# The second MLP of the last two sequences by single sequences, gelu and exp written back to PSUM, a new order of steps

## The edit

For the second MLP, sequences 2 and 3 form groups of one (H2A, H2B and MOD with 256 columns; the first MLP stays at two), and its last two tiles' products (END) are of sequence 3 alone. For these two sequences cms is added to the residual ahead of MOD, which then starts a fresh sum: that of sequence 2 in one bank of acc, that of sequence 3 over both. The whole gelu and the exp are written back into PSUM in place of SBUF. An up-projection whose row halves take a bank each (wide) is now that of sequence 3 alone. Its turned rows take two banks too, with the full copy on VectorE. Normalised rows of layers 0 and 2 are all computed by VectorE; before, ScalarE computed them, save half of those of sequences 2 and 3 in layer 2. The last layer's centring moves from U to F. D waits for its halves one by one. The lists of order and of who splits which piece are new throughout.

```diff
 CHUNKS = ((0, 1), (2, 3))
+GROUPS = ((0, 1), (2,), (3,))
+WIDE = (3,)
+ROWS_ON = """
+VV N.00 N.01 N.02 N.03 N.20 N.21 N.22 N.23
+"""
...
-H2B.16 H2B.17 F.30 MOD.15 RB.22 END.0 RB.23 Z.20 END.1 Z.21 Z.31 D.22 Z.30 U.22 D.23 N.22 U.23 T.22 N.23
-WARM.8 D.32 T.23 U.32 D.33 F.32 U.33 F.33 WARM.6
+H2A.20 MOD.10 F.30 H2B.13 H2A.15 MOD.11 adp.32 D.31 MOD.12 H2A.17 H2A.16 H2B.14 MOD.13 H2B.15 H2B.16 MOD.14
+H2A.22 H2A.21 H2B.17 Z.20 MOD.15 H2A.25 MOD.16 MOD.17 H2B.20 Z.21 H2B.21 RB.22 H2A.23 U.31 H2A.24 F.31 H2B.22
+D.22 MOD.20 MOD.21 adp.33 U.22 N.22 RB.23 H2B.23 H2B.24 H2B.25 MOD.22 H2A.26 T.22 MOD.23 H2A.27 MOD.24 H2B.26
+H2B.27 D.32 MOD.25 END.0 Z.30 END.1 Z.31 U.32 D.23 U.23 N.23 WARM.8 T.23 F.32 D.33 U.33 F.33
...
             m = hid(0 if kind == "H1" else 1, *i)
-            return [(act["hidden"], 2 * (m + 1))]
+            return [(dve["hidden"], m + 1)]
...
-                    gelu_pair(act_h[:, k % 2, HI, :], act_full[:, k % 2, :], bank("D", i)[:, 0, :],
+                    gelu_pair(act_h[:, k % 2, HI, :], bank("D", i)[:, 1, :], bank("D", i)[:, 0, :],
...
-                    gelu_pair(hidden[:, m % HID_SLOTS, HI, 0:w], hidden_full[:, m % 2, 0:w], src,
+                    gelu_pair(hidden[:, m % HID_SLOTS, HI, 0:w], src, src,
...
-                        a.activation(prob[:, tt, :], bank("S", i)[:, tt, :], ACT.Exp, bias=nmax[:, i, tt:tt + 1],
+                        a.activation(bank("S", i)[:, tt, :], bank("S", i)[:, tt, :], ACT.Exp, bias=nmax[:, i, tt:tt + 1],
...
+                    if wide(i):
+                        for kf in (1, 0):
+                            if kf == 1:
+                                v.wait_ge(pe["T"], k)
+                            else:
+                                v.wait_ge(act["T_hi"], KF * (k - 1) + 1)
+                            v.tensor_scalar(full[:, b % 2, kf, :], turned(i, kf), ev(b, GAMMA[l] + kf),
+                                            bsum[:, b, kf:kf + 1], ALU.mult, ALU.add).then_inc(dve["T_full"], 1)
...
+                    if not carried(i):
+                        for kf in range(KF):
+                            for b in CHUNKS[i]:
+                                v.scalar_tensor_tensor(out=res[:, b, kf, :], in0=acc[:, kf, b % 2 * S:(b % 2 + 1) * S],
+                                                       scalar=rbias[:, kf, b:b + 1], in1=res[:, b, kf, :],
+                                                       op0=ALU.add, op1=ALU.add).then_inc(dve["CE_res"], 1)
...
+                    else:
+                        v.wait_ge(dve["CE_res"], res_count[chunk_of_group[g]])
+                        v.tensor_tensor(z, sums_of(b, kf), z, ALU.add).then_inc(dve["z"], 1)
...
+                    v.wait_ge(s_gb[b % 2], 16 * (b // 2 + 1))
+                    for tt in range(TT):
+                        v.scalar_tensor_tensor(out=res[:, b, tt, :], in0=up(i, tt), scalar=mv[:, n, b, tt, 0:1],
+                                               in1=gb[:, b % 2, 0, :], op0=ALU.subtract, op1=ALU.mult)\
+                            .then_inc(dve["centred"], 1)
```

More of the change, by code:

```diff
@@ L65 @@
 SPLITS = """
[L66 to L70, removed]
+AP mn.0 adp.02 w.5 w.4 w.0 adp.03 w.11 adp.22
+AV x.0 adp.00 x.2 mn.1 w.9 w.3 w.8 adp.31
+PV x.1 mn.3 w.15 w.1 w.10 w.13 w.18 w.19 adp.32
+VP adp.01 x.3 adp.20 w.7 w.17 w.14 adp.21 adp.23 adp.33
+VV mn.2 w.2 w.12 w.16
 """
@@ L84 @@
 BIAS_ON = """
-A RB.00 RB.01 RB.02
-V RB.03 RB.21
+A RB.01 RB.02
+V RB.21
 """
@@ L120 @@
 SPLIT_OF = splitters()
+ROWS_OF = {word: line.split()[0] for line in ROWS_ON.splitlines() for word in line.split()[1:]}
 BIAS_OF = {word: line.split()[0] for line in BIAS_ON.splitlines() for word in line.split()[1:]}
@@ L139, in build, with carried @@
     where = {step: n for n, step in enumerate(ORDER)}
-    LAST = len(CHUNKS) - 1
-    chunk_of = {b: c for c, seqs in enumerate(CHUNKS) for b in seqs}
+    LAST = len(GROUPS) - 1
+    group_of = {b: g for g, seqs in enumerate(GROUPS) for b in seqs}
+    chunk_of_group = [next(c for c, seqs in enumerate(CHUNKS) if set(group) <= set(seqs)) for group in GROUPS]
+    groups_of = [[g for g in range(len(GROUPS)) if chunk_of_group[g] == c] for c in range(len(CHUNKS))]
+    def carried(c):
+        return CHUNKS[c] in GROUPS
     def wide(i):
-        return i[0] != 0 and i[1] in CHUNKS[LAST]
-    def rows_on(i):
-        return "AV" if wide(i) else "AA"
+        return i[0] != 0 and i[1] in WIDE
+    for l in LAYERS[:2]:
+        for b in range(B):
+            assert wide((l, b)) or len(set(rows_on((l, b)))) == 1
     needed_until = {"U": ("N", "F"), "S": ("E",), "H2A": ("H2B",)}
@@ L155, in build @@
         if kind in ("WARM", "BC", "D", "U", "T", "MN", "Y", "V", "S", "PT", "A", "H1", "H2A"):
-            for part in range(TT if kind == "U" and wide(i) else 1):
+            for part in range(TT if kind in ("U", "T") and wide(i) else 1):
                 k = min(range(RING), key=lambda m: free_at[m])
@@ L170, in hid @@
         return hid_of[(phase, c, ht)]
[L173 to L176, removed]
+    for kind in ("H1", "H2B", "CMS"):
+        at = [n for n, (k, i) in enumerate(ORDER) if k == kind]
+        assert at == sorted(at) and [i for k, i in ORDER if k == kind] == sorted(i for k, i in ORDER if k == kind)
+    for g in range(len(GROUPS)):
         for ht in range(HT):
-            assert where[("H1", (c, 0))] < where[("H2A", (c, ht))] < where[("H2B", (c, ht))]
+            assert where[("H1", (chunk_of_group[g], 0))] < where[("H2A", (g, ht))] < where[("H2B", (g, ht))]
     for b in range(B):
@@ L308, in build, with t_full @@
                     mine[(i, tt)] = len(mine) + 1
+        n_full = {"A": {}, "V": {}}
+        for kind, i in ORDER:
+            if kind == "T":
+                mine = n_full["V" if wide(i) else "A"]
+                mine[i] = KF * (len(mine) + 1)
+        def t_full(i):
+            return (dve["T_full"], n_full["V"][i]) if wide(i) else (act["T"], n_full["A"][i])
         def rows_done(i, tt):
@@ L393, in layer_in, with cols, one_bank, sum_banks @@
             return (xmid if l == 3 else xin)[:, part, b % 2]
-        def cols(c):
-            seqs = CHUNKS[c]
+        def cols(seqs):
             return slice(seqs[0] % 2 * S, (seqs[-1] % 2 + 1) * S)
[L400 to L408, removed]
-        def sums_of(b, kf):
[L411 to L415, removed]
+        def one_bank(g):
+            return len(GROUPS[g]) == 1 and g < LAST
+        def sum_banks(g):
+            return {g % 2} if one_bank(g) else {0, 1}
+        def sums(g, kf):
+            return acc[:, g % 2, kf * S:(kf + 1) * S] if one_bank(g) else acc[:, kf, cols(GROUPS[g])]
+        def sums_of(b, kf):
+            g = group_of[b]
+            return sums(g, kf) if one_bank(g) else acc[:, kf, cols((b,))]
+        def seqs_of(phase, n):
+            return GROUPS[n] if phase else CHUNKS[n]
+        def width(phase, n):
+            return len(seqs_of(phase, n)) * S
         def pair(kind, i, part):
@@ L446, in bias_ready @@
                 eng.wait_ge(dve["z_lo"], max(z_count(b, kf) for kf in range(KF)))
+        early = [(word.split(".")[0], int(word.split(".")[1])) for word in EARLY.split()]
+        assert not any(place_before[piece] for piece in early)
         block = ctx.enter_context(nc.Block())
@@ L451, in _ @@
         def _(sp):
[L452 to L453 removed]
+            role = []
             def load(kind, i):
@@ L481, in load_rows @@
                              .rearrange("o (l n) -> (o l) n", l=ROWS4)).then_inc(s_rows[b], 16)
-            first = [("adp", (0, 0)), ("adp", (0, 1))]
-            rest = [p for p in PIECES if p not in first + [("x", 0), ("x", 1)]]
-            for piece in first + rest:
+            mine = [p for p in PIECES if p not in early]
+            for piece in mine:
+                if piece[0] == "adp" and not role:
+                    _, role = nc.values_load_multi_w_load_instructions(roles[0:1, 0:B], engines=SP_ONLY, min_val=0,
+                                                                       max_val=E - 1)
                 if piece[0] == "x":
@@ L549, in _ @@
         def _(a):
-            for b in range(2):
-                a.dma_start(res[:, b].rearrange("p a b -> p (a b)"), xs[b, :, :]).then_inc(s_x[b], 16)
+            for piece in early:
+                if piece[0] == "x":
+                    src = xs[piece[1], :, :].rearrange("p (a b) -> p a b", a=KF)
+                else:
+                    src = weights[{"mn": 0, "w": 4}[piece[0]] + piece[1], :, :]
+                a.dma_start(source(piece), src).then_inc(landed(piece)[0], 16)
             a.wait_ge(dve_const, 1)
@@ L605, in _ @@
                     for kf in range(KF):
-                        a.activation(xmid[:, HI, b % 2, kf, :], bank("T", i)[:, kf, :], ACT.Identity,
+                        if wide(i) and kf == 1:
+                            v_done = dve["T_full"], n_full["V"][i] - 1
+                            a.wait_ge(*v_done)
```

(97 more changed lines are left out.)

136 lines of the change are left out of this document (51 added, 85 removed).

## What the kernel has to compute

```
adapter(x):  h = gelu(x @ W_down[role] + b_down[role])          # 256 -> 128
             y = x + h @ W_up[role] + b_up[role]                # 128 -> 256
             return layernorm(y) * gamma[role] + beta[role]
block(x):    q, k, v = x @ Wq, x @ Wk, x @ Wv
             o = softmax(q k^T / 16) v @ Wp + bp
             cms = gelu(o @ cW1 + cb1) @ cW2 + cb2 + one_hot(code)      # first MLP, 256 -> 1024 -> 256
             mod = gelu(concat(o, cms) @ mW1 + mb1) @ mW2 + mb2         # second MLP, 512 -> 1024 -> 256
             return clip(x + cms + mod, 0, 1)
x = adapter_L0(x); x = block(x); x = adapter_L2(x); return adapter_L3(x)
```

## The kernel as it stood

| | |
|---|---|
| time, median of 3 (us) | 196.52 (196.46 to 197.23) |
| profiled execution: time, span (us) | 195.78, 193.5 |
| TensorE matmul busy | 178.9 us (92%) |
| VectorE busy | 118.1 us (61%) |
| ScalarE busy | 109.6 us (57%) |
| GpSimd busy | 48.8 us (25%) |
| chain that ended last | TensorE 73%, ScalarE 11%, VectorE 10%, issue 4%, GpSimd 1% |
| granted TensorE clock | 0.999 |

### Profiler output for the unedited kernel

The page is one execution under the profiler, slowest core; times in us unless marked ns, Lnnn a source line. Parts: engine busy times, 40 slices in busy tenths (PEclk is TensorE's granted clock), DMA queues, the critical chain, the costliest instruction groups (busy, mean ns, idle before and its releaser), DMA issues.

```text
span 193.5 us, 2876 instructions
## 1 busy us (share of the span) xinstructions
PE 178.9 (92%) x974; PEld 151.4 (78%) x974; DVE 118.1 (61%) x279; ACT 109.6 (57%) x209; POOL 48.8 (25%) x60
## 2 busy tenths in 40 slices
PE   5879899989999999999999999999999999967871
PEld 4659798988888887988888888888888888746750
DVE  1796788876667965632226885534351537798385
ACT  3369979796769934685254545433792443513830
POOL 3157491445661300000000061105000124023111
PEclk9999999999999999999999999999999999999999
DMA  3967584233117053000000000000000000440003
GB/s 111 270 221 222 173 310 116 56 112 108 54 55 217 5 170 101 3 0 0 0 0 3 0 0 2 2 3 0 0 0 0 3 0 0 106 112 0 0 3 108
DMA packets 7822, 12.82 MB, mean 66 GB/s; under 512 B 1136, under 2 KB 2176, under 8 KB 7808
## 3 DMA queue, kind: packets, MB, share of 16 engines
q1 hardware_dynamic: 7520, 12.11, 20.7%
q10 hardware_dynamic: 288, 0.52, 0.8%
HBM read 11.59 MB, written 1.05 MB: 65 GB/s over the span
## 4 chain that ended last, share of the span: by engine, by line
PE 73%; ACT 11%; DVE 10%; issue 4%; POOL 1%; DVEq 0%; POOLq 0%; ACTq 0%
PE ring L868 45%; PE acc L1060 21%; PE ring L883 2%; ACT yn L589 2%; ACT xmid L606 2%; PE ring L946 1%; DVE bn L738 1%; DVE res L835 1%; PE ring L989 1%; PE ring L931 1%; ACT res L610 1%; DVE xmid L782 1%; PE ring L926 1%; ACT res L570 1%; DVE res L750 1%
## 5 line engine op out<-in xcount | busy, mean ns | idle before, releaser
L868 PE MATMUL ring<-attn,w 128*128 128x512 f32 x192 | 47.1, 391 | 0.8 <-DVE attn L807 0.8
L813 DVE TENSOR_TENSOR hidden<-hidden_full,hidden 128x512 fp32r<-128x512 f32 x32 | 23.7, 743 | 36.1 <-ACT hidden_full L558 36.1
L1060 PE MATMUL acc<-hidden,w 128*128 128x512 f32 x180 | 45.1, 391 | 0.0
L557 ACT ACTIVATE hidden<-ring,sv 128x512 fp32r<-128x512 f32 x32 | 22.2, 692 | 35.9 <-PE ring L868 26.5
L868 PEld LDWEIGHTS ring<-attn,w 128*128 128x128 f32 x192 | 35.6, 188 | 8.1 <-issue 1.0
L1060 PEld LDWEIGHTS acc<-hidden,w 128*128 128x128 f32 x180 | 33.2, 188 | 6.5
L868 PE MATMUL ring<-cms,w 128*128 128x512 f32 x96 | 24.0, 393 | 0.0
L558 ACT ACTIVATE hidden_full<-ring,sv 128x512 f32<-128x512 f32 x32 | 21.9, 685 | 0.0
L545 POOL TENSOR_TENSOR rstd<-veps,mhalf 128x2 f32<-128x2 f32 x12 | 8.6, 716 | 50.9 <-DVE veps L744 50.6
L868 PEld LDWEIGHTS ring<-cms,w 128*128 128x128 f32 x96 | 17.7, 188 | 3.9 <-DVE cms L823 0.3
L531 POOL TENSOR_TENSOR w<-raw,w 128x512 fp32r<-128x512 f32 x13 | 15.8, 1224 | 15.3 <-ACT w L565 13.8
(11 more groups left out here) (99 smaller groups left out, 273.0 us busy)
## 6 DMA issues: line engine op xcount, KB each, us to landing
raw<-in_weights SPq DMA_DIRECT2D x24, 256.0 KB, 3.6
raw<-in_adapters SPq DMA_DIRECT2D x8, 256.0 KB, 2.8
raw<-in_adapters SPq DMA_DIRECT2D x4, 261.5 KB, 2.9
gb<-in_expert_rows SPq DMA_DIRECT2D x4, 256.0 KB, 4.1
out_x<-res SPq DMA_DIRECT2D x8, 128.0 KB, 1.8
res<-in_xs ACTq DMA_DIRECT2D x2, 256.0 KB, 3.0
res<-in_xs SPq DMA_DIRECT2D x2, 256.0 KB, 3.6
full<-in_expert_rows SPq DMA_DIRECT2D x4, 4.0 KB
```

The source lines that it names most:

```text
L557: a.activation(hi, src, ACT.Gelu, bias=bias).then_inc(done, 1)
L813: v.tensor_tensor(hidden[:, m % HID_SLOTS, LO, 0:w], hidden_full[:, m % 2, 0:w], hidden[:, m % HID_SLOTS, HI, 0:w].bitcast(F32), ALU.subtr ...
L868: ins = t.matmul(out, l, r, start=(start and n == 0), stop=(stop and n == len(todo) - 1))
L1060: ins = t.matmul(sums(c, ft), w[:, p, ht, ft * P:(ft + 1) * P], hidden[:, m % HID_SLOTS, q, 0:width(c)], start=(phase == 0 and ht == 0 and ...
```

## A guess before measuring

TensorE was taken to bound the second MLP of sequences 2 and 3, but not the tail; the split's gain of 4.2 us and the new front's 0.8 gave 191.5 us, range 188.5 to 194.8.

## Measured

The edit hardly moved the run time (-0.48%).

The kernel after takes 196.44 us (median of 20 runs, 194.99 to 198.09), the kernel before, on the same chip, 196.96 us (20 runs, 195.79 to 198.37). The ratio is 0.9952, 95% interval 0.9929 to 0.9975: faster by half a per cent, where 2.6% was forecast. The ratio is taken over fast runs alone, so it is not quite the quotient of the two medians. The profiled run of the kernel after took 194.99 us with a span of 193.2 us and a mean granted clock of 0.985. It is its shortest, as that of the kernel before (195.78 us) is among its shortest. Most runs of the kernel after have a span of 194.4 to 194.8 us and a granted clock of 0.971 to 0.979; the experiments with dummy products bear on what they lose.

The account below looks back on a forecast made before the run.

Parts of the forecast that it names:

- the split of the second MLP: Sequence 2 finishes its second MLP first and runs its chain under sequence 3's matmuls; end at 189.3, a gain of 4.2 us.
- TensorE sets the pace of the second MLP and the tail does not: TensorE busy for all 47.2 us from 119 to 166.2, then not the limit in a tail of 27.3 us.
- all 38 products that were forecast: Sequence 2's 12 last MLP products (1.4 us), 12 first adapter products (1.4), up-projection with turns (some 1.6) enter the full stretch.
- halved tiles cost TensorE nothing: Second MLP of sequences 2 and 3: 256-column products at 0.120 us, 512-column ones at 0.228, so halving should be free.
- 4.4 us of work move into the stretch: Sequence 2's work moves into TensorE's full stretch, shifting the last two products' start from 166.2 to about 170.6 us.
- the tail began at 166.2 us: Last two MLP products taken to start at 166.2 us in the kernel before, with a tail of 27.3 us behind.
- sequence 3 alone needs 15.0 us from its residual to the end: Last chain, from about 174.3 us: 18.2 us before, less waits of 1.4 and 0.8 and a copy of 1.0.
- The wait of 1.4 us for VectorE: Sequence 3's last chain: rstd done at 179.9, next step at 181.3 because of sequence 2's rows; about 1.4 us to go.
- The copy moved to VectorE: Sequence 3's last chain: the full copy leaves ScalarE and runs beside it on VectorE, saving 1.0 us.
- the 0.8 us that other places were to give: Sequence 3's last chain: about 0.8 us of waiting for VectorE at other places was to go.
- the new front gains 0.8 us: New front order, where TensorE was busy 10.12 of 11 us: a gain of 0.8 us, uncertain to 2 us.
- written-back gelu makes TensorE wait for banks: Banks held until VectorE reads gelu: 0.4 us stall at 16 half tiles, 6.4 us, about 198 us; slower overall 0.05.

## Afterwards

### Why the prediction was wrong

The forecast was 191.5 us, 5.0 us less; measured were 196.44, 0.5 us less. The range (188.5 to 194.8) did not hold the time. The direction was right, but by luck: 4.2 of the 5.0 us were to come from the split of the second MLP, and the split gave nothing. The main cause is that letting sequences 2 and 3 run their second MLP one after the other takes off the tail what it adds ahead of it. With that step put back to a pair in the kernel after, and 12 dummy products that hold the clock early on in both, the kernel takes 194.57 us as a pair and 194.48 split (0.9879 and 0.9880 of the kernel before, each good to about 0.005). In the traces the stretch from the first up-projection of layer 2 to the last MLP products grows from 48.6 to 55.2 us, and the tail behind it shrinks from 26.2 us as a pair (26.6 with the dummies) to 19.7. The second cause is a fall of TensorE's clock in the new front order: the dummies alone take the kernel after from 196.44 to 194.48 us (1.4 us by the ratios to the kernel before on each chip).

**That TensorE sets the pace of the second MLP and the tail does not: right.** TensorE was busy for all of 119 to 166.2 us before and after, and its share of the chain that ended last rose from 73% to 87%. The work of sequence 2 did move from the tail to that stretch, all 38 products that were forecast, and each us of it cost a us there.

**That halved tiles cost TensorE nothing: wrong.** The prediction had both durations in hand, 0.120 us for 256 columns and 0.228 for 512, and two of the first are 0.240. With only these products halved in the kernel before, the stretch grew by 1.5 us and the kernel took 198.45 us against 196.96 (+0.8%, interval +0.4 to +1.2%). That is 12 ns for each of the 126 products halved in that stretch. The Trainium skill (TensorE: Matmul & The Clock Gate, "Wait — 56ns, not 53.3ns?") states a fixed cost of about 2.5 ns per product on top of its columns at 2.4 GHz; by that figure 126 further products would cost an estimated 0.3 us. The measurement here is several times that, and it decides.

**That 4.4 us of work move into the stretch: too small, 6.5 us.** In the kernel after 132 products are halved ahead of the last ones, an estimated 1.6 us at 12 ns each. Of the 0.5 us that are left, 0.4 show where sequence 2's rows are turned between halved steps: those four turns take 0.66 us in place of 0.44 and the step behind them 0.93 in place of 0.72.

**That the tail began at 166.2 us: misread.** In the kernel before one more step of the second MLP ran from 165.95 us, and the last products started at 167.31. The tail was 26.2 us long, so 1.1 us of the forecast gain was never there.

**That sequence 3 alone needs 15.0 us from its residual to the end: 16.0 us** (177.2 to 193.2). The wait of 1.4 us for VectorE, before the last rows are normalised, is gone as forecast: the rows start 0.03 us after their rstd. The copy moved to VectorE was to bring 1.0 us and brought 0.4: from where VectorE takes up the rows to the last low part it is 3.65 us against 4.02. Only the first of the two copies had stood on the path before (the low parts began at 184.40, the second copy ended at 184.76), and ScalarE's two high parts now take 1.21 us in place of 1.02, as it waits for VectorE to leave the second bank. From there to the end it is 7.8 us against 8.2, 0.4 of the 0.8 us that other places were to give. One reason shows: sequence 2 has not left VectorE altogether. Its last normalisation still stands there ahead of the low part of sequence 3's last gelu, which ScalarE had finished at 185.78 us and VectorE took up at 186.17 in a run with TensorE's clock held up to there.

Together: 1.6 + 0.5 + 1.1 + 1.0 = 4.2 us, the whole of the forecast gain of the split.

**That the new front gains 0.8 us: the order does, the clock takes it back.** With 12 dummy products that hold the clock the first up-projection of layer 2 starts at 117.43 us, 1.2 us earlier than before. Without the dummies TensorE had 1.5 to 2.5 us of work from 12 to 16 us in four profiled runs with the new front, against 3.73 in the kernel before; in three of the four the granted clock then fell to 0.50, and the same 28 products took 5.0 to 6.0 us in place of 3.5. In the fourth (1.53 us of work) the clock stayed at 1.00 and that start came at 118.32; there TensorE also took up the first loaded rows 0.5 us later than in the run with the dummies (7.18 against 6.68 us), so not all of the difference is the clock's. The fall is not certain in a single run, but 18 of 20 runs of the kernel after were longer than that one by 1 us or more; those runs were not traced. The Trainium skill (TensorE: Matmul & The Clock Gate, Part 1) says that the half clock is the engine's default state and that activity releases it; the fall after a thin stretch and its absence with dummy products agree, though one run of the four kept the full clock.

**That written-back gelu makes TensorE wait for banks (the way to a slower kernel, 198 us): did not happen.** Its condition was a stall of 0.4 us at each half tile; in the whole stretch TensorE is busy without a gap, and only 0.5 us of it are neither moved nor halved work. What the write-back is worth by itself was not tried; ScalarE's whole gelu of 512 columns went from 685 to 657 ns, off the path.

**A theory that fell after the result:** that the half clock in the last 10 us costs 1.5 to 2.5 us. With 20 dummy products there in place of 8 the clock was 1.00 from 184.5 to 188.5 us, where it had been 0.61, and the tail was 19.7 us in both; in another run, with a mean clock of 0.81 over the tail, it was 19.9.

What stays open: which part of the rest of the change (order, splits, rows on VectorE, write-back) makes the 1.2% (2.4 us) that both kernels gain once the clock holds. The traces show 1.2 us of it, the earlier front; but the traced run of the kernel before is itself 1.2 us shorter than its median, and no longer run of it was traced.

### What to carry to other kernels

Taking work out of a tail under a full engine gains only what the tail shortens beyond what the full engine now does more; write both sums from the same mark, and price halved tiles at their own measured duration. A chain that is alone at the end keeps its length: before counting on it, list what every engine still has queued in front of each of its steps. When a new order thins TensorE's work early in a kernel, look at the granted clock of that stretch in more than one run; a dozen dummy products in a known wait were worth more here (2.0 us by the medians) than the split (0.1 us).

### What the runs showed of the hardware

Halved products of 256 columns leave no gap in the weight loads: they are busy for 27.20 of 27.2 us, against 22.95 with 512 columns. The same thin stretch of TensorE (1.5 to 2.5 us of work from 12 to 16 us) was followed by the half clock in three profiled runs and not in a fourth; the run with the least work, 1.53 us, was the one that kept 1.00. And what a half clock costs depends on who ends the chain: 0.61 from 184.5 to 188.5 us cost the split kernel nothing that the tail shows, as VectorE would have held the same step as long, while 0.50 from 174 to 176 us, with TensorE on the chain, goes with a tail 0.4 us longer in the pair.
